# Long convolution filters: whole filter rows stored from one partition, a second DMA queue for the first filters, and fewer warm-up products

**Trace summary.** The page is one execution under the profiler, slowest core; times in us unless marked ns, Lnnn a source line. Parts: engine busy times, 40 slices in busy tenths (PEclk is TensorE's granted clock), DMA queues, the critical chain, the costliest instruction groups (busy, mean ns, idle before and its releaser), DMA issues.

```text
span 584.3 us, 11699 instructions
## 1 busy us (share of the span) xinstructions
PE 576.6 (99%) x3782; PEld 518.1 (89%) x3783; DVE 474.2 (81%) x734; ACT 272.8 (47%) x521; POOL 0.2 (0%) x4
## 2 busy tenths in 40 slices
PE   8899999999999999999999999999999999999997
PEld 3799999999999999999999999999999999999996
DVE  5588888888888888888888888888888888888885
ACT  2545545545545545545445445445445444444441
POOL 0000000000000000000000000000000000000000
PEclk9999999999999999999999999999999999999999
DMA  5899999999999999999999999999999999999943
GB/s 193 265 407 413 414 414 413 413 415 416 414 411 398 382 380 386 393 393 385 389 385 377 411 384 379 401 378 371 400 380 399 400 379 382 391 378 403 391 163 144
DMA packets 73767, 218.98 MB, mean 375 GB/s; under 512 B 7456, under 2 KB 24608, under 8 KB 73760
## 3 DMA queue, kind: packets, MB, share of 16 engines
q1 hardware_dynamic: 73760, 218.89, 97.8%
HBM read 151.56 MB, written 67.31 MB: 375 GB/s over the span
## 4 chain that ended last, share of the span: by engine, by line
PE 97%; DVE 1%; DMA 1%; issue 0%; SPq 0%; ACT 0%; DVEq 0%
PE psz L253 19%; PE psy L299 15%; PE psy L301 15%; PE psy L300 15%; PE psz L252 10%; PE psz L251 10%; PE psz L250 10%; DMA t_stage<-filters_reversed 1%; PE psy L228 0%; DVE turns L393 0%; DMA filters_reversed<-grow 0%; DVE rest L399 0%; DVE whole L396 0%; DVE reduced L402 0%; DVE y_out L450 0%
## 5 line engine op out<-in xcount | busy, mean ns | idle before, releaser
L352 ACT CAST z_hi<-psz 128x512 fp32r<-128x512 f32 x256 | 150.2, 587 | 288.5 <-PE psz L253 288.5
L433 DVE TENSOR_TENSOR z_lo<-psz,z_hi 128x512 fp32r<-128x512 f32 x256 | 176.5, 690 | 81.0 <-ACT z_hi L352 81.0
L450 DVE SCALAR_TENSOR_TENSOR y_out<-x_side,bias_bc,psy 128x512 f32<-128x512 f32 x256 | 190.1, 743 | 14.6 <-PE psy L301 0.5
L253 PE MATMUL psz<-t_raw,x_raw 128*128 128x128 f32 x1022 | 196.3, 273 | 0.0
L250 PE MATMUL psz<-t_hi,x_hi 128*128 128x256 f32 x511 | 175.1, 343 | 0.0
L299 PE MATMUL psy<-z_hi,t_hi 128*128 128x512 f32 x384 | 162.3, 423 | 0.0
L253 PEld LDWEIGHTS psz<-t_raw,x_raw 128*128 128x128 f32 x1022 | 158.6, 191 | 0.0
L301 PE MATMUL psy<-z_lo,t_hi 128*128 128x512 f32 x384 | 150.7, 393 | 0.0
L300 PE MATMUL psy<-z_hi,t_lo 128*128 128x512 f32 x384 | 150.0, 390 | 0.0
L252 PE MATMUL psz<-t_hi,x_lo 128*128 128x256 f32 x511 | 144.7, 283 | 0.0
L251 PE MATMUL psz<-t_lo,x_hi 128*128 128x256 f32 x511 | 143.9, 282 | 0.0
(11 more groups left out here) (33 smaller groups left out, 35.8 us busy)
## 6 DMA issues: line engine op xcount, KB each, us to landing
x_raw<-x_dram SPq DMA_DIRECT2D x128, 512.0 KB, 8.2
x_side<-x_turned_dram SPq DMA_DIRECT2D x128, 512.0 KB, 9.1
out_dram<-y_out SPq DMA_DIRECT2D x128, 512.0 KB, 7.4
t_stage<-filters_reversed SPq DMA_DIRECT2D x63, 256.0 KB, 8.7
nets<-networks SPq DMA_DIRECT2D x2, 194.0 KB, 2.5
t_stage<-filters_reversed SPq DMA_DIRECT2D x2, 128.0 KB, 3.3
decay_sb<-decay SPq DMA_DIRECT2D x1, 128.0 KB, 2.8
filters_reversed<-grow SPq DMA_DIRECT2D x4, 32.0 KB, 1.9
```

The source lines that it names most:

```text
L253: return pe.matmul(ps[:, 0:H], raw, t_raw[:, c, f, :], start=False, stop=True)
L352: nc.scalar.copy(z_hi[:, s, :, a, :], psz[:, s, a, :, :]).then_inc(z_hi_done, 1)
L433: nc.vector.tensor_tensor(z_lo[:, s, :, a, :], psz[:, s, a, :, :], z_hi[:, s, :, a, :].bitcast(F32), ALU.subtract).then_inc(z_lo_done, 1)
L450: nc.vector.scalar_tensor_tensor(out=y_out[:, q, a, :, :], in0=x_side[:, side_slot(q), a, :, :], scalar=scale, in1=psy[:, s, a, :, :], op0 ...
```

**Timings so far.**

| | before |
|---|---|
| time, median of 3 runs (lowest, highest) | 588.26 us (586.49, 588.69) |
| the profiled execution: its time, its span | 586.38 us, 584.3 us |
| TensorE busy | 576.6 us, 99% of the span |
| VectorE busy | 474.2 us, 81% |
| ScalarE busy | 272.8 us, 47% |
| data moved, mean rate | 218.98 MB, 375 GB/s |
| first real product begins | 17.82 us after the span's start |

**Computes.**

```python
def implicit_filter(z, w1, b1, w2, b2, w3, b3, wo, freq, t, deltas):
    h = sin(freq * (z @ w1 + b1))
    h = sin(freq * (h @ w2 + b2))
    h = sin(freq * (h @ w3 + b3))
    return (h @ wo) * exp(-t * abs(deltas))      # 256 taps x 64 channels

hx, hy = implicit_filter(z, Xw1, ...), implicit_filter(z, Yw1, ...)
k = transpose(einsum('ijk,imk->ijmk', hx, hy)[0], (2, 0, 1))
k_f = rfft2(k, s=(512, 512)) / 512
u_f = rfft2(x, s=(512, 512))
y = irfft2(u_f * k_f, s=(512, 512))[..., :256, :256]
out = y + x * bias[:, None, None]
```

**Change tried.**

- The last network product of a filter puts both halves of the taps on the same 64 partitions, in two PSUM banks, and the multiplication by the decay writes whole rows of 256 taps; `grow` holds the zeros behind them, written once by VectorE, and one transfer of 64 rows stores a filter (before: two half-row stores a filter, and one more for the zeros). The decay table and the banks of the other layers are laid out to match.
- X's store is issued by SyncE as before. Y's store and the loads of the first channel's X and Y, and of channels 1 and 2, are issued by ScalarE. x 3 and its side block are issued right behind X's store; x 4 and what follows waits until the first X filter has landed.
- The warm-up multiplies a constant that is there from the start. One product follows each network product (before: 2, 3 and 3); after the last layer's there are 2 for X and 12 for Y (before: 18 after both).

```diff
...
-WARM_LAYER = (2, 3, 3)
-WARM_END = 18
+WARM_LAYER = (1, 1, 1)
+WARM_END = (2, 12)
...
 STEPS = 3
 WARM_START = 5
-WARM_LAYER = (2, 3, 3)
-WARM_END = 18
+WARM_LAYER = (1, 1, 1)
+WARM_END = (2, 12)
...
         cols = [nets[:, f, H + (LAYERS + 1) * ORDER:] for f in range(2)]
         rate = sb("rate", [P, 2])
-        decay_sb = sb("decay_sb", [P, 2, H])
+        decay_sb = sb("decay_sb", [C, 2, 2, H])
         bias_bc = sb("bias_bc", [P, C])
         turns = sb("turns", [P, 2, H])
         whole = sb("whole", [P, 2, H])
         rest = sb("rest", [P, 2, H])
         reduced = sb("reduced", [P, 2, H])
         hidden = sb("hidden", [P, 2, H])
-        grow = sb("grow", [P, 2, H])
-        idle = sb("idle", [P, 2 * S], mybir.dt.bfloat16)
+
+        grow = sb("grow", [C, 2, GROW])
+
+        idle = nc.const_aps.tensor_like(1.0, nets[:, 0, 0:1], mybir.dt.bfloat16)
...
         def layer_product(l, f):
-            return psz[:, l % 2, f, 0, 0:H]
+            return psz[:, f, l % 2, 0, 0:H]
+
+        def row_products(f):
+
+            return psz[0:C, f, :, 0, 0:H]
         def side_slot(q):
...
                 sp.dma_start(t_stage[:, c, :, :], src).then_inc(t_landed[c], 16)
-            def store_rows(f):
-                for g, part in enumerate(halves):
-                    dst = bass.AP(grev.tensor, f * C * GROW + g * H, [[GROW, C], [1, H]])
-                    sp.dma_start(dst, grow[part, f, :]).then_inc(rows_stored[f], 16)
-
             for f in range(2):
                 sp.dma_start(nets[:, f, :], networks[f, :, :]).then_inc(nets_landed[f], 16)
-            sp.dma_start(decay_sb[:, :, :].rearrange("p f k -> p (f k)"), decay).then_inc(tables_landed, 16)
-            sp.wait_ge(idle_ready, 1)
-            dst = bass.AP(grev.tensor, S, [[GROW, P], [1, P]])
-            sp.dma_start(dst, idle[:, 0:2 * P].bitcast(F32)).then_inc(zeros_stored, 16)
+            sp.dma_start(decay_sb[:, :, :, :].rearrange("c f g k -> c (f g k)"), decay).then_inc(tables_landed, 16)
             sp.dma_start(bias_bc[:, :], bias.partition_broadcast(P)).then_inc(bias_landed, 16)
             for q in range(3):
                 load_x(0, q)
             load_side(0, 0)
-            sp.wait_ge(rows_ready[0], 1)
-            store_rows(0)
-            sp.wait_ge(rows_ready[1], 1)
-            store_rows(1)
-            sp.wait_ge(zeros_stored, 16)
-            sp.wait_ge(rows_stored[0], 32)
-            first = bass.AP(grev.tensor, 0, [[1, P], [1, S]])
-            sp.dma_start(t_stage[:, 0, 0, :], first).then_inc(t_first_landed, 16)
-            sp.wait_ge(rows_stored[1], 32)
-            second = bass.AP(grev.tensor, C * GROW, [[1, P], [1, S]])
-            sp.dma_start(t_stage[:, 0, 1, :], second).then_inc(t_landed[0], 16)
-            load_t(0, 1)
+            sp.wait_ge(rows_ready[0], 2)
+            sp.dma_start(grev[0:C, :], grow[:, 0, :]).then_inc(rows_stored[0], 16)
             load_x(0, 3)
             load_side(0, 1)
+
+            sp.wait_ge(t_first_landed, 16)
             load_x(0, 4)
-            load_t(0, 2)
             load_side(0, 2)
             load_x(0, 5)
             load_side(0, 3)
+            sp.wait_ge(rows_stored[1], 16)
             load_t(0, 3)
             load_x(0, 6)
...
             def warm_up(count):
                 for _ in range(count):
-                    pe.matmul(psy[:, 0, 0, :, :], idle[:, 0:P], idle[:, :], start=True, stop=True)
-
-            pe.wait_ge(idle_ready, 1)
+                    pe.matmul(psy[:, 0, 0, :, :], idle.broadcast_to([P, P]), idle.broadcast_to([P, 2 * S]), start=True, stop=True)
+
             warm_up(WARM_START)
...
                     else:
                         pe.wait_ge(nets_landed[f], 16)
-                    for rows in halves:
+                    for g, rows in enumerate(halves):
                         k = slice(rows.start, rows.start + E) if l == 0 else rows
                         src = zt[f][k, :] if l == 0 else hidden[k, f, :]
-                        mm = pe.matmul(layer_product(l, f)[rows, :], weights[f][l][k, :], src,
-                                       start=True, stop=True)
+                        to = row_products(f)[:, g, :] if l == LAYERS else layer_product(l, f)[rows, :]
+                        mm = pe.matmul(to, weights[f][l][k, :], src, start=True, stop=True)
                     mm.then_inc(mlp_product[f], 1)
-                    if l < LAYERS:
-                        warm_up(WARM_LAYER[l])
-            warm_up(WARM_END)
+                    warm_up(WARM_LAYER[l] if l < LAYERS else WARM_END[f])
             def product(ps, hi, lo, raw, c, f):
...
             split_x(0, 0)
             split_x(0, 1)
+            act.wait_ge(rows_ready[1], 2)
+            act.dma_start(grev[C:P, :], grow[:, 1, :]).then_inc(rows_stored[1], 16)
+            act.wait_ge(rows_stored[0], 16)
+            first = bass.AP(grev.tensor, 0, [[1, P], [1, S]])
+            act.dma_start(t_stage[:, 0, 0, :], first).then_inc(t_first_landed, 16)
+            act.wait_ge(rows_stored[1], 16)
+            second = bass.AP(grev.tensor, C * GROW, [[1, P], [1, S]])
+            act.dma_start(t_stage[:, 0, 1, :], second).then_inc(t_landed[0], 16)
+            for c in range(1, 3):
+                src = bass.AP(grev.tensor, c * GROW, [[1, P], [C * GROW, 2], [1, S]])
+                act.dma_start(t_stage[:, c, :, :], src).then_inc(t_landed[c], 16)
             act.wait_ge(t_first_landed, 16)
             nc.scalar.copy(t_hi[:, 0, 0, :], t_stage[:, 0, 0, :]).then_inc(first_hi, 1)
...
         @block.vector
         def _(dve):
-            nc.vector.memset(idle[:, :], 0.0).then_inc(idle_ready, 1)
+            for f in range(2):
+                nc.vector.memset(grow[:, f, S:GROW], 0.0).then_inc(rows_ready[f], 1)
             for q in range(PAIRS):
                 dve.sem_inc(y_stored[q], 16)
...
             for f in range(2):
                 dve.wait_ge(mlp_product[f], LAYERS + 1)
-                nc.vector.tensor_tensor(backwards(grow[:, f, :]), layer_product(LAYERS, f), decay_sb[:, f, :],
+                row = backwards(grow[:, f, 0:S].rearrange("c (g k) -> c g k", g=2))
+                nc.vector.tensor_tensor(row, row_products(f), decay_sb[:, f, :, :],
                                         ALU.mult).then_inc(rows_ready[f], 1)
             dve.wait_ge(bias_landed, 16)
...
             at += a.shape[1]
-    decay = decay_table(seq, channels, 2 * seq).reshape(2, channels, 2, H)[:, :, ::-1].transpose(2, 1, 0, 3)
+    decay = decay_table(seq, channels, 2 * seq).reshape(2, channels, 2, H)[:, :, ::-1].transpose(1, 0, 2, 3)
     args = [
         given("x_dram", x_pairs.reshape(channels, 2, P, 4 * seq)),
         given("x_turned_dram", x_turned.reshape(len(turned), 2, P, 4 * seq)),
         given("networks", networks.reshape(2, P, -1)),
         given("bias_dram", inputs["L0_conv_bias"]),
-        given("decay", decay.reshape(P, seq)),
+        given("decay", decay.reshape(channels, 2 * seq)),
     ]
     out = nc.dram_tensor("out_dram", (channels, 2, P, 4 * seq), mybir.dt.from_np(x.dtype), kind="ExternalOutput").ap()
...
```

More of the change, by code:

```diff
@@ L98, in build_program @@
         psy = ctx.enter_context(nc.psum_tensor("psy", [P, 2, 2, 2, S], F32))
-        idle_ready = sem("idle_ready")
         nets_landed = [sem(f"nets_landed{f}") for f in range(2)]
@@ L110, in build_program @@
         rows_stored = [sem(f"rows_stored{f}") for f in range(2)]
-        zeros_stored = sem("zeros_stored")
         x_landed = [sem(f"x_landed{q}") for q in range(PAIRS)]
```

**Forecast.** TensorE was taken to set the time, so only its first real product's start counted: 0.6 us gained on stores, less 0.15 for multiplication and 0.15 for the 1 MB, leaves 0.3, giving 587.9 us, range 586.2 to 589.3.

**Effect.** About level: a run takes 0.40% more time than it did.

The changed kernel took 589.92 us (median of 7 runs, 589.62 to 589.99), the kernel before 587.93 us beside it (7 runs, 586.37 to 588.69): a ratio of 1.0040, 95% interval 1.0025 to 1.0055. It is 2.0 us slower. The kernel before spreads over 2.3 us, the changed one over 0.4; the profiled execution of the kernel before, shown ahead of the prediction, was one of its quick ones (586.38 us, span 584.3), so that the two traces differ by more than the medians: the span after is 587.6 us.

What follows compares the result with a forecast made beforehand.

Steps and rivals of the forecast that it cites:

- TensorE sets the time: Whole kernel: TensorE never waits again after its first real product at 17.82 us; its longest wait, 1.6 us, is just before.
- VectorE's row multiplication: X's multiplication before its store: 64 partitions instead of 128 with twice the elements, 0.29 us becoming about 0.45, 0.15 later.
- the forecast 0.45: X's path to the first real product: 0.6 us gained by one store instead of two, less 0.15 for the multiplication.
- the flight of 1.89 us for the store: X's store ahead of its load: its flight was to stay at 1.89 us, as the load's at 3.07.
- the price of the 1 MB: x 3 and its side block flying beside Y's store and X's load: 0.15 us taken back from the gain.
- ScalarE is free to issue the load at once: Issue of X's load after its store: no delay counted on ScalarE.
- should not add a wait: Y's filter: arrives with the same advance or a little less, needed by TensorE only after the first unit's products.
- worth only what it moves the first real product: Start of the kernel: the change gains what it moves that moment, about one part in a thousand for each 0.6 us.
- strongest way to the other side: First pair's stage 1 at half pace costs 2.3 us, crowded loads 1 more: 591.5 us; slower by over 0.5% given 0.07.
- VectorE paces the networks: The networks' phase before the first real product: VectorE sets its pace; no size given.
- fewer warm-ups free TensorE and not the chain: The networks' phase: fewer warm-up products there relieve TensorE but do not shorten the chain; no size given.

**Why the prediction was wrong.**

**The main cause.** The forecast was 587.9 us, about 0.3 less than the kernel before; the kernel got 2.0 us slower (589.92 against 587.93). The change issues x 3 and its side block (the images of a later pair, 512 KB each, 1 MB together) right behind X's store, and so ahead of Y's store and of X's load. While that 1 MB flies the DMA engines are 84 to 98% busy, and Y's store of 96 KB takes 4.36 us. With the two loads put back behind the first filter's landing, and everything else of the change kept, Y's store takes 2.2 us and the kernel 586.59 us instead of 589.92: 3.3 us, more than the whole loss. With the two loads moved early in the kernel before, and nothing else changed, it takes 590.33 us instead of 587.35; there X's load is also issued 0.97 us later, because the two loads stand ahead of it on SyncE's queue. What makes the small store slow beside the bulk loads, inside the DMA engines or in memory, no run shows.

The late Y store costs time twice. ScalarE waits for it ahead of X's rounding: of the 1.62 us by which the first real product starts later than with the two loads put back (19.62 against 18.00), 0.54 are X's filter landing later and 1.08 are that wait and the loads issued behind it. And Y's filter and the next channel's are loaded only after that store, so that TensorE could not have gone on at its quick pace behind the first product: with its clock held at 1.00 it waited for them.

**What was right.** TensorE sets the time, and all of the difference arises at its start: 1.80 us ahead of the first real product and 1.55 between it and the first product of stage 2, 3.35 together, against 3.3 between the spans. VectorE's row multiplication took 0.42 us as forecast (0.45). X's load was issued earlier, but by 0.25 us and not by the forecast 0.45: the prediction kept the flight of 1.89 us for the store, and the one store of whole rows took 2.1.

**The step that failed: the price of the 1 MB.** The prediction took 0.15 us back for letting x 3 and its side block fly beside Y's store and X's load, and gave no row for that price. They cost X's load about 0.5 us of flight (4.0 against 3.51 with them put back; it was 3.07 before, so 0.4 more is not theirs) and Y's store about 2.2 (4.36 against 2.2). The trace of before showed idle DMA engines in that stretch, 16 to 30% busy, and that looked like free room; it was the room in which two small transfers that follow each other had been quick.

The Trainium skill, in "DMA: Bandwidth & Descriptors", section "Issuing engines are not separate DMA queues", says that transfers issued by different engines run on the same 16 DMA engines and interleave there. The runs agree: Y's store took 4.36 us on ScalarE's queue beside the 1 MB, and 4.05 us on SyncE's queue behind it, so the second queue made Y's store no quicker.

**The second step that failed: "ScalarE is free to issue the load at once".** The prediction let ScalarE issue X's load, and counted nothing for what else it issues. ScalarE was free for X's load. But the program order on ScalarE puts a wait for Y's store and three more loads between that issue and the rounding of X. X's filter was there at 17.99 us, and the rounding began at 19.07. The prediction said that Y's filter "should not add a wait"; in the changed kernel Y's store is what the chain runs over. Nor is the change worth only what it moves the first real product, as the prediction had it: that is 1.80 of the 3.35 us. With Y's store quick, the same order costs nothing: with the two loads put back ScalarE has issued all by 16.8 us and X lands at 17.4.

**The clock.** The prediction's strongest way to the other side was slow first products and crowded loads together, 591.5 us. Both came: the granted clock fell to 0.50 after the pause of 3.7 us and the way to the first product of stage 2 took 1.55 us longer. But the slow products were no price of their own. With 27 warm-up products in place of 12 the clock read 1.00 from 20 to 24 us and the kernel took 589.82 us against 589.92: its first product came 0.22 us later, and the quick products then waited 0.22 us for Y's filter and 0.59 for the next channel's operands, which the late Y store holds up as well; the latency of the product behind each wait is most of the rest.

**Why the medians differ by only 2.0 us.** The kernel before took 586.37 to 588.69 us, and its trace is of 586.38; the changed kernel took 589.62 to 589.99. What lifts most executions of the kernel before seems to be its warm-ups. At TensorE's slow pace (a warm-up product of 512 columns in 0.43 us, 1.2 GHz) a network product and three warm-ups take 2.02 us, and VectorE needs 1.17 for a filter and layer, so three warm-ups hold VectorE up whenever the engine gets quick late. The prediction said that VectorE paces the networks; that held in the profiled execution, which was quick by about 5 us, and not in all: in the changed kernel with three warm-ups after most network products and an engine quick by about 10.5 us, X's row was multiplied at 13.41 us instead of 11.33. With one warm-up product after each network product, and nothing else changed, the kernel before took 586.81 us instead of 587.35 (0.9978 to 1.0000 of it, at the edge of noise); none of its 10 runs lay above 587.5, against 8 of 19. It is not the whole account: the changed kernel with the two loads put back has one as well, and 2 of its 10 runs took 588.0 us.

The new counts have a price as well. The prediction said that fewer warm-ups free TensorE and not the chain; in the changed kernel the chain passes over the two products put behind X's last network product, and Y's row is multiplied at 12.85 us instead of 12.24. With the old counts back the changed kernel took 588.92 us instead of 589.92, though with runs up to 592.75; how much of that 1.0 us is these two products was not tested.

The change as it would be without the early 1 MB is 0.9982 of the kernel before (0.9971 to 0.9992). How much of that the rows and ScalarE's queue bring beside the warm-ups isn't settled: the first product then starts at 18.00 us, no earlier than the 17.82 of a quick execution before, so no gain of theirs was shown. Why X's load takes 3.51 us there, with Y's store beside it, stays open too.

**What to carry to other kernels.**

A stretch in which the DMA engines look idle may be the stretch in which a chain of small dependent transfers is quick; before moving a bulk load into it, list every small store and load that has yet to be issued, and put the bulk behind the last of them that something waits for. When an engine takes over the issuing of transfers, look at what stands behind each of its waits in program order: a wait for a later store ahead of the work on an earlier load ties the two together. Work that only keeps an engine warm must fit the gap at the engine's slow pace, not at the quick one at which a lucky trace shows it.

**What was unexpected of the hardware.**

A 96 KB store took 4.36 us instead of 2.2 with 1 MB in flight, although the 1 MB was on another queue.

TensorE gets quick at different moments in executions of nearly the same program: with two and three warm-ups after a network product by about 5 us in one trace and by about 10.5 us in another, and with one, in the changed kernel, only in the last group of warm-ups. With 27 products at the end instead of 12, a program that is the same until then, it was quick by 4.4 us and slow again from about 8 to 14, where the granted clock reads 0.50; it had not been idle for more than 0.64 us at a time before it fell. The Trainium skill, in "TensorE: Matmul & The Clock Gate", section "What's actually happening", says that the number of slow products varies between runs of one kernel; these traces agree.

The granted clock of the profile reads 1.00 in the first 20 us of the changed kernel, while a warm-up product there takes 0.43 us, twice the 0.22 of the quick pace. So early in this trace the duration of a known product tells the pace, and that row doesn't. And the length of a pause doesn't settle it: after 3.7 us the granted clock fell to 0.50 in the changed kernel, and after 2.5 us in the changed kernel with the old warm-up counts; after 3.1 us in the kernel before with x 3 and its side block early it stayed at 1.00.
